# Projections two slots later in a gated attention and feed-forward kernel, with the value products spread as one, two, one

### What does this kernel compute?

```python
x = x + jnp.tanh(g_xattn[0]) * _L0_xattn_ref(_layernorm(x, axis=-1), ctx_2048, ...)
x = x + jnp.tanh(g_ffn[0]) * _L0_ffn_ref(_layernorm(x, axis=-1), w_gate_up, w_down)

# _L0_xattn_ref: x is (4, 512, 512), 16 heads of 128 in 8 groups
ln_out = _ln(hidden_states, ln_w, ln_b)
q = _ln(_fp8_linear_pertensor(ln_out, wq, wq_scale, q_in_scale).reshape(b, s, g, hpg, d), qln_w, qln_b)
k = _ln(_fp8_linear_pertensor(ln_out, wk, wk_scale, k_in_scale).reshape(b, s, g, d), kln_w, kln_b)
v = _fp8_linear_pertensor(ln_out, wv, wv_scale, v_in_scale).reshape(b, s, g, d)
core = _gqa(q, k, v).reshape(b, s, nh * d)
qx = _ln(_fp8_linear_pertensor(ln_out, wqx, wqx_scale, qx_in_scale).reshape(b, s, g, hpg, d), qxln_w, qxln_b)
kx, vx = jnp.split(jnp.einsum('bsi,oi->bso', cond, w_kv_x), 2, axis=-1)
kx = _ln(kx.reshape(b, sc, g, d), kxln_w, kxln_b)
xout = _gqa(qx, kx, vx.reshape(b, sc, g, d)).reshape(b, s, nh * d)
catq = _div_clamp_fp8(jnp.concatenate([core, xout], axis=-1), proj_smooth)
return jnp.einsum('bsi,oi->bso', catq, wproj) * (proj_in_scale * proj_w_scale)

# _L0_ffn_ref: activations rounded to 8 bits per row, weights to -1, 0, 1 times a scale
h = bitlinear(x, w_gate_up); a, b = jnp.split(h, 2, axis=-1)
return bitlinear(jax.nn.silu(a) * b, w_down)
```

### Which lines change?

Everything that hangs on the projections' place is set two slots later: the projections, the ramp's loads and starts, the stores of the prepared weights. The loop begins at -26 instead of -28. The four value steps of a block are issued as one, two, one, none over four slots instead of one, one, two, none. The first head stands at slot 10 instead of 9; the other five stay. The reloads of weights move by one slot against the rest. Turned inputs come one or two slots earlier, and the split of the context two later. Round 1 waits for four of its six prepared weight pieces at its first tile instead of all six; the wait for the rest before the context part already stood there. Loads for the second stage move by one or two slots.

```diff
-FIRST, PAST = -28, NSLOT + 20
+FIRST, PAST = -26, NSLOT + 20
 PVLAG = 9
-PVS = ((0,), (1,), (2, 3), ())
-GEMM_AT = 7
+PVS = ((0,), (1, 2), (3,), ())
+GEMM_AT = 9
 TILES = ((0, 0), (0, 1), (1, 0), (1, 1), (2, 0), (2, 1), (3, 0), (3, 1))
-HEADS_AT = (9, 12, 14, 16, 18, 22)
-FACTORS_AT = 4
+HEADS_AT = (10, 12, 14, 16, 18, 22)
+FACTORS_AT = 6
 TILE_LOAD = (-8, -4, -3, -1, -13, -12)
-RAMP_LOAD = (-29, -28, -27, -22, -20, -19)
-W0_AT = -24
+RAMP_LOAD = (-27, -26, -25, -20, -20, -19)
+W0_AT = -22
...
-STORE_W = 8
+STORE_W = 10
...
-WG_AT, CAT_AT, X2_AT = (444, 488), (472, 496), 506
+WG_AT, CAT_AT, X2_AT = (444, 490), (474, 498), 507
...
-SCALE_AT = {"sum": 303, "whole": 307, "fac": 308}
+SCALE_AT = {"sum": 303, "whole": 308, "fac": 309}
...
-    "turn": (20, 26, 36, 52),
+    "turn": (19, 24, 35, 51),
...
-    "parts": (102, 102, 102, 102),
+    "parts": (104, 104, 104, 104),
...
-                nw, j = divmod(n + 8 + 2 * SLOTS, SLOTS)
+                nw, j = divmod(n + 7 + 2 * SLOTS, SLOTS)
...
-                            q.wait_ge("w_dn", it * 6 + (6 if it else 4))
+                            q.wait_ge("w_dn", it * 6 + (6 if it > 1 else 4))
```

### What did one profiled run look like?

The page is one execution under the profiler, slowest core; times in us unless marked ns, Lnnn a source line. Parts: engine busy times, 40 slices in busy tenths (PEclk is TensorE's granted clock), DMA queues, the critical chain, the costliest instruction groups (busy, mean ns, idle before and its releaser), DMA issues.

```text
span 1858.9 us, 35181 instructions
## 1 busy us (share of the span) xinstructions
PE 1629.7 (88%) x11164; PEld 1007.7 (54%) x11164; DVE 1575.9 (85%) x3451; ACT 1350.9 (73%) x3351; POOL 1095.2 (59%) x1421
## 2 busy tenths in 40 slices
PE   2478899788999998899899888999999879999996
PEld 1355555455656665566566555666666434444442
DVE  7569899999898899988888999999988856777774
ACT  6468998777889987898898788998988842222222
POOL 3677888876776777776777667777767530000000
PEclk9889999999999999999999999999999989999997
DMA  3357899889999998899899998999999966322200
GB/s 101 96 149 168 190 192 211 174 187 193 203 226 202 194 224 180 191 208 249 192 207 200 229 193 195 233 231 222 217 232 181 205 157 214 105 69 80 69 18 17
DMA packets 669597, 325.48 MB, mean 175 GB/s; under 512 B 552288, under 2 KB 595424, under 8 KB 669152
## 3 DMA queue, kind: packets, MB, share of 16 engines
q1 hardware_dynamic: 669408, 323.17, 77.5%
HBM read 140.61 MB, written 48.23 MB: 102 GB/s over the span
## 4 chain that ended last, share of the span: by engine, by line
PE 41%; DVE 26%; POOL 12%; ACT 8%; issue 7%; DMA 4%; SPq 1%; ACTq 0%; DVEq 0%; POOLq 0%
PE psum L699 7%; PE psum L687 6%; PE psum L654 6%; PE psum L741 6%; PE psum L716 6%; DVE pp L981 5%; DVE nmx L971 5%; PE psum L661 3%; DMA pt<-pp 3%; PE psum L758 3%; PE psum L674 2%; POOL wbt L1513 2%; POOL qk L1566 2%; ACT pp L1330 1%; POOL ars L1544 1%
## 5 line engine op out<-in xcount | busy, mean ns | idle before, releaser
L687 PE MATMUL psum<-qk 128*128 128x512 f16 x1536 | 421.9, 384 | 29.0 <-DVE pp L981 22.9
L699 PE MATMUL psum<-pt,vv 128*128 128x512 f16 x1536 | 398.5, 382 | 55.8 <-ACT cy L1338 40.6
L654 PE MATMUL psum<-wbt,xqt 128*128 128x256 f16 (+1 forms) x4096 | 411.3, 251 | 25.1 <-DVE xqt L898 11.1
L654 PEld LDWEIGHTS psum<-wbt,xqt 128*128 128x128 f16 x4096 | 333.6, 100 | 135.5 <-issue 20.4
L1319 ACT ACTIVATE psum<-psum,nmx 128x512 f32<-128x512 f32 x512 | 344.4, 673 | 84.9 <-DVE nmx L971 80.4
L981 DVE SCALAR_TENSOR_TENSOR pp<-psum,prs,pp 128x512 f16<-128x512 f32 x512 | 378.5, 739 | 5.5 <-ACT pp L1330 5.2
L971 DVE TENSOR_REDUCE nmx<-psum 128x1 f32<-128x512 f32 x512 | 344.5, 673 | 36.7 <-PE psum L687 35.2
L1330 ACT ACTIVATE pp<-psum,prs 128x512 f16<-128x512 f32 x512 | 356.7, 697 | 18.5 <-DMA pt<-pp 18.2
L699 PEld LDWEIGHTS psum<-pt,vv 128*128 128x128 f16 x1536 | 147.5, 98 | 252.5 <-issue 70.0
L1566 POOL TENSOR_TENSOR qk<-y,qk 128x512 f16<-128x512 f32 x192 | 233.7, 1217 | 16.0
L687 PEld LDWEIGHTS psum<-qk 128*128 128x128 f16 x1536 | 143.8, 99 | 114.7 <-DVE pp L981 26.0
(11 more groups left out here) (176 smaller groups left out, 2711.1 us busy)
## 6 DMA issues: line engine op xcount, KB each, us to landing
wbt<-ws SPq DMA_DIRECT2D x192, 256.0 KB, 3.8
ws<-wbt SPq DMA_DIRECT2D x64, 256.0 KB, 4.0
catd<-cy SPq DMA_DIRECT2D x64, 256.0 KB, 3.3
raw<-in_wgu SPq DMA_DIRECT2D x64, 256.0 KB, 3.6
raw<-in_w SPq DMA_DIRECT2D x32, 384.0 KB, 3.7
wbt<-catd SPq DMA_DIRECT2D x6, 2048.0 KB, 9.8
pt<-pp SPq DMA_TRANSPOSE x512, 3.7
raw<-in_wp SPq DMA_DIRECT2D x32, 256.0 KB, 3.8
```

Source lines behind the costliest of these rows:

```text
L654: ins = e.matmul(bank[:, o0:o0 + c1 - c0], xv[:, v, kt * 512 + tt * 128:kt * 512 + (tt + 1) * 128], wb[i][:, h, kt, c0:c1], start=kt == 0 ...
L687: ins = e.matmul(SB(n), qk[i][:, jq, u, ss], qk[i][:, jk, w, :], start=k == 0, stop=k == 2)
L699: ins = e.matmul(OB, v[:, t, u, att, :], src[:, w, t, :], start=t == 0 and k == 0, stop=t == 3 and k == 2)
```

### How long did it take before?

| what | before |
|---|---|
| median of three runs | 1861.62 us |
| profiled execution | 1860.7 us, span 1858.9 us |
| busy over the span | PE 1629.7, DVE 1575.9, ACT 1350.9, POOL 1095.2 us |
| 150 to 350 us, busy of 200 | PE 170.9, DVE 183.3, ACT 176.5 |
| 550 to 750 us | PE 184.5, DVE 180.9, ACT 175.1 |
| 750 to 950 us | PE 185.0, DVE 178.9, ACT 174.3 |
| 950 to 1150 us | PE 180.1, DVE 189.3, ACT 170.3 |
| 1150 to 1350 us | PE 197.4, DVE 192.9, ACT 182.7 |
| 700 to 740 us, busy of 40 | PE 34.4, DVE 39.4 |
| 1020 to 1060, 1060 to 1100, 1100 to 1140 us | DVE 39.8, 39.7, 39.8 |
| granted clock of TensorE, mean | 0.976 |

### What did the forecast say?

No single engine was taken to bound the attention slots, so gain could come only from stalls and the ramp: 11 us of 29 us of waits plus about 3 us, 1862 - 14 = 1848 us, range 1830 to 1864.

### Did it help?

The kernel needs nearly the same time, 0.43% less.

The changed kernel takes 1854.93 us (median; 1847.79 to 1858.16), against 1861.86 us before: a ratio of 0.9957, 95% interval 0.9947 to 0.9967. That is 7 us, or 0.4%, less; the forecast was 1848 us, 14 us less.

A forecast was written before the change was run, and what follows sets the result against it.

The forecast's parts named there:

- Evening out TensorE's slots: Attention slots: TensorE work per four slots from 2.81, 1.52, 2.19, 2.61 to 2.17, 2.81, 2.19, 1.96 us; sum stays 9.13.
- more work between a block's last value step and the next block's first: TensorE's waits for the value bank's copy: 3.50 us of other work instead of 3.04 covers each, up to 14 us less.
- The moved turns: Heads and turns waiting on the one short bank: three of four turns get three slots before the next head, up to 15 us less.
- The ramp: Kernel's start: two projection slots leave it for the attention's end, where projections have stopped, about 3 us less.
- The discount: Copy and head waits together: about half of 29 us counted as gain, 11 us, since VectorE is nearly full beside them.
- The way to the other side: Slots with two value steps and a head hold 3.47 us, not 3.27: 26 us added, 1888 us; chance 0.08 for over 1% slower.

The follow-up runs named there:

- balanced, not later: Kernel before with the two half tiles exchanged from round 2 on: 1863.95 us, ratio 1.0008; again, except each batch's first round: 1861.01 us, 0.9980.
- later, not balanced: Changed kernel with value steps and turns put back, plus the two half tiles exchanged from round 2 on: 1861.15 us, ratio 0.9997.
- the first balanced one: Kernel before with the two half tiles exchanged from round 2 on, each batch's first round included: 1863.95 us, ratio 1.0008.

### Why was the prediction right in direction and twice too large?

**The main cause.** Setting the projections two slots later, with all that hangs on them, is what made the kernel faster. With the value products and the turned inputs put back, and only the projections, the first head, the factor products, the split of the context, the ramp, the stores and the loads moved, it took 1852.3 us against 1862.1 (ratio 0.9948, 0.9928 to 0.9967), no less of a gain than the whole change (0.9957, 0.9947 to 0.9967). The other two parts named in the change gave nothing: without the new layout of the value products it took 1851.7 us, without the moved turns 1851.7 us. The forecast's range, 1830 to 1864 us, was wide enough to hold half of the gain that it named; that the time fell inside it says little for its terms, of which two failed.

**Evening out TensorE's slots: right in kind, and not the whole of it.** The forecast had a light slot behind a double one vanish, and more work between a block's last value step and the next block's first. The wait for the bank's copy fell by 16.1 us where up to 14 was forecast. But the same balance, made by exchanging the two half tiles without moving anything later (except in each batch's first round), gave a ratio of only 0.9980 (0.9964 to 0.9996). The forecast also credited the balance to the layout one, two, one, which by its own costs wasn't needed: with the projections later, one, one, two gives slots of 2.17, 2.17, 2.83 and 1.96 us and the same cover. In the old place that layout made the kernel slower (1868.4 us, 1.0038), with VectorE waiting 38.4 us for the context part instead of 15.8; there it sets 1.29 us of value steps ahead of the 1.31 us context part.

The traces of all eleven kernels say where balance and lateness act. Each number is the length of a stretch in one execution, and two executions of nearly the same program differed by 2.8 us over slots 0 to 96 (us, from the start of an exponential to that of another):

| projections | slots 64 to 80 | slots 96 to 112 | slots 96 to 304 |
|---|---|---|---|
| as before (four kernels) | 53.6 to 53.8 | 47.0 to 48.2 | 569.9 to 573.4 |
| balanced, not later (two) | 55.4, 55.4 | 47.7, 47.2 | 567.7, 569.5 |
| later, not balanced (one) | 53.8 | 47.7 | 563.9 |
| later and balanced (four) | 55.9 to 56.6 | 43.9 | 553.6 to 555.1 |

The balance by itself brought almost none of the 15 us; lateness by itself brought 6, with two added context waits of 3.8 and 3.0 us inside the stretch. The whole is there only with both. Balance also has a price: slots 64 to 80 are some 2 us longer in all six kernels that have it.

**What the rest of the shift gives** is, as far as shown, room for what stands beside the projections. In the first batch, the kernel before has a slot of 5.0 us and one of 4.9 in a row, slots 101 and 102 (each from the start of its exponential to that of the next); the changed one has 3.4 and 2.6 there, then 4.0 and 4.3 in the next two where there were 3.5 and 2.0, and the 18 slots around take 49.0 us instead of 53.1. In slot 102 ScalarE had the softmax, a head and the context's split in one row, ahead of the bank's copy (kernel before, ScalarE in order of time):

```profile
433.62 0.79 ACT L1312 ACTIVATE y<-psum,hb,hw 128x512 f32<-128x512 f32 x1
434.28 2.20 ACT L1287 ACTIVATE ctxh<-xt 128x512 f16<-128x512 f32 x4
436.36 0.64 ACT L1355 ACTIVATE raw<-raw 128x512 f32<-128x512 f16 x1
...
438.29 0.71 ACT L1338 ACTIVATE cy<-psum,kfac 128x512 bf16<-128x512 f32 x1
```

Moving the split alone brought slot 102 down to 2.9 us and gave nothing in the time (ratio 0.9999, 0.9986 to 1.0012): it then came too late for the first context part, with a new wait of 7.1 us in three. Moving GpSimd's factor products alone brought slot 101 down to 3.8 us and gave nothing either (0.9999, 0.9988 to 1.0011): in the rounds behind, slot 5 fell by 0.42 us and the next four rose by 0.66. Neither pays by itself. How much of the rest belongs to which pair of moves stays open: the later kernel without balance also carried an added context wait (10.9 us in three), as did the first balanced one (12.4 us).

**The moved turns: a term that failed.** Up to 15 us were put on three slots instead of two between a turned input and the next head. That wait did fall by 12.5 us. But the turn itself now waited 9.2 us behind the head ahead of it, from 1.4, and the scale's small product 3.2 us behind a turn. With the turns put back both of these were gone, 15.5 us of the head waits were there again, and the time was no longer than that of the changed kernel. The longer wait for VectorE ahead of the scores, 25.6 us instead of 16.5, is not of the turns: it was 25.0 us with them put back.

**The ramp: missed.** 3 us were forecast for two projection slots leaving the ramp. The first exponential starts at 115.3 us instead of 114.6, and between 113.3 and 115.3 in all eleven traces, with no gain where the ramp is shorter. TensorE is busy for only 10.6 us of 50 to 75 us and 16.1 us of 75 to 100 us there (kernel before), so its work hardly is what the ramp's length hangs on; at the other end, slots 448 to 511 took 1.7 us more.

**The discount was too small.** Of 29 us of waits, 11 were taken as gain, and called about half of them. Four waits grew by 28.0 us against the 28.6 us that the two named ones lost; only with the smaller waits that fell too is TensorE's total lower, by 9.7 us. One cost wasn't in the sum: the small product that gathers a round's weight maxima (line 600) went from 2.0 to 9.9 us of waiting for GpSimd. It is 4.1 us with the value products and the turns put back. Slots 0 to 96 are 4.5 us longer in the trace, of which some 2 are those of slots 64 to 80; the rest is no more than the 2.8 us by which two executions of nearly the same program differed there.

**The way to the other side didn't happen.** It had four of six heads fall into the slot with two value steps and each such slot set the pace, 26 us slower. They did fall there, but the slot is lighter than the 3.47 us it was given: that sum took 0.66 us for a head, read where TensorE had stood idle ahead of it, and one in a full row costs 0.44, so the slot holds 3.25. And the stretch in which TensorE is full, slots 368 to 448, took 197.2 us instead of 197.6: as the sum of its work stayed, so did the time, whichever way it lay in the slots.

### What carries over to other kernels?

In a kernel in which three engines are each 85% busy or more and run in order, removed waits of one can come back as waits elsewhere: here 28.6 us of waits went and the kernel gained 7. Count what is left when the engine beside it is asked to deliver earlier. Before moving a heavy side job out of a crowded slot, look at its deadline: here the split of the context had two slots of room only once its consumer had moved as well. And when a change has several parts, run the largest alone: two of the three named here could have been left out.

### What did the runs show of the hardware that was not expected?

One VectorE operation takes 0.68 us or up to 1.64 us by what GpSimd does beside it. The subtraction that makes the low part of the output weights (kernel before):

```profile
L1017 DVE TENSOR_TENSOR raw<-raw,wps x32: 676/1032/1640, 429.8 to 979.9; 128x512 f16<-128x512 f32 x32
```

The longest ones start right after a GpSimd operation with two operands has begun (timelines of VectorE and GpSimd, kernel before):

```profile
475.69 1.63 DVE L1017 TENSOR_TENSOR raw<-raw,wps 128x512 f16<-128x512 f32 x1 [1.38 <-POOL wps L1585]
```

```profile
475.04 0.62 POOL L1585 TENSOR_SCALAR wps<-raw 128x512 f16<-128x512 f32 x1
475.62 1.15 POOL L1578 TENSOR_TENSOR cy<-cy,cc 128x512 f16<-128x512 bf16 x1
```

GpSimd's ends at 475.62 + 1.15 = 476.77 us and VectorE's at 475.69 + 1.63 = 477.32, that is 0.55 us later, a little less than the 0.68 us that it takes by itself. VectorE waits for the split (line 1585), and its release starts both at nearly the same time. Of the 32 in the kernel before, 11 took 1.63 or 1.64 us, all begun just behind a GpSimd operation with two operands (lines 1566 and 1578, 1.15 us or more); 6 took 1.03 to 1.09 us, behind one with a single operand (line 1560, 0.62 us); 15 took 0.68 or 0.69 us. It goes the other way too: where VectorE's was first, at 583.30 us, GpSimd's operation of line 1566 that began at 583.37 took 1.62 us instead of 1.15. The Trainium skill, SBUF — State Buffer, section "SBUF: two separate sides", says that a VectorE operation with two SBUF inputs and a GpSimd operation that reads SBUF take a shared pair of ports in turn, each for the whole instruction; the trace agrees, with 1.63 us against 0.68. In the changed kernel 4 of the 32 took 1.63 or 1.64 us and 15 took 0.90 to 1.36: the change made the collisions shorter and did not remove them.
